# Windowed attention on TensorE: both halves of a pair turned, scored and mixed back to back

### Which function is being tuned?

```python
def attn_layer(x, Wqkv, qs, ksc, Wo):            # x is shift_tokens(x); 16 heads of 64
    q, k, v = heads(split(x @ Wqkv))
    q, k = rotary(l2norm(q) * qs), rotary(l2norm(k) * ksc)
    # windows of 32 queries, each looks at its own 32 keys and the 32 before
    sim = einsum('bhwie,bhwje->bhwij', q, k2) * 8
    attn = softmax(where(mask, -max, sim), -1)
    return einsum('bhwij,bhwje->bhwie', attn, v2) @ Wo

def ffn_layer(x, g, bln, W1, b1, W2, b2):        # x is shift_tokens(x)
    a, gate = split((layernorm(x) * g + bln) @ W1 + b1)
    return a * gelu(gate) @ W2 + b2
# x = x + attn_layer(...); x = x + ffn_layer(...)
```

### What does the change do?

On TensorE a slot went project, turn 0, scores 0, mix 0, turn 1, norm, scores 1, mix 1, with `extra` 0, 1, 2 in between. Now it goes project, turn 0, `extra` 0, turn 1, scores 0 and 1, mix 0 and 1, `extra` 1, norm, `extra` 2. On ScalarE `copy_turned` 1 is moved ahead of the exponentials, both of which come before `inverse_norm`. On VectorE both `center` come before both denominators, on GpSimd both `probabilities` come at the end of the slot. Pieces of the output projection and of the feed-forward part move to other slots, and the wait for the feed-forward weights moves from the head of a pass into `scale_normed`. The number of matmuls and of elementwise operations stays the same.

```diff
--- before.py
+++ after.py
@@ -727,7 +727,7 @@
     NORM_SHIFT = 2.0 ** 30
     PASSES = DEPTH * SEQS
     V_TILES = T // P
-    V_AT = {0: {0: 0}, 1: {0: 1}, 2: {0: 2}, 3: {0: 3}, 4: {0: 4, 2: 5}, 5: {0: 6}, 6: {0: 7}}
+    V_AT = {0: {0: 0}, 1: {0: 1}, 2: {0: 2}, 3: {0: 3}, 4: {0: 4}, 5: {0: 5, 2: 6}, 6: {0: 7}}
     V_MOVES = 16 * (3 * V_TILES - 1)
     QK_MOVES = 16 * 4
     with ExitStack() as ctx:
@@ -948,11 +948,11 @@
                     move_quad(it, 1)
                     if fresh:
                         load_quad(l + 1, 1)
-                    move_values(it, 4)
                     if not first or b >= 1:
                         shift_ffn(it - 1, (b - 1) % SEQS)
                     if b == 0 and not first:
                         load_out(l)
+                    move_values(it, 4)
                     move_values(it, 5)
                     move_values(it, 6)
                     move_quad(it, 2)
@@ -1132,31 +1132,31 @@
 
             def extra(it, h, e, cur, prev, prev2):
 
+                if prev and h == 4 and e == 0:
+                    attention_out(it, 6)
+                    attention_out(it, 7)
+                if prev and h == 5 and e == 2:
+                    variance(it - 1)
                 if cur and e in V_AT.get(h, {}):
                     values(it, h, e, V_AT[h][e])
                 if prev2:
-                    if h == 0 and e != 1:
-                        linear_up(it - 2, e)
-                    if h == 1:
-                        down(it - 2, e)
+                    if h == 0:
+                        (linear_up, down, down)[e](it - 2, (2, 0, 1)[e])
+                    if h == 1 and e == 0:
+                        down(it - 2, 2)
                 if prev:
-                    if h == 2 and e == 2:
-                        attention_out(it, 0)
-                        attention_out(it, 1)
-                    if h == 3:
-                        for k in ((2,), (3, 4), (5,))[e]:
-                            attention_out(it, k)
-                    if h == 4 and e == 0:
-                        attention_out(it, 6)
-                        attention_out(it, 7)
-                    if h == 5 and e == 0:
+                    if 1 <= h <= 3 and e > 0:
+                        attention_out(it, 2 * h - 3 + e)
+                    if h == 4 and e == 2:
                         mean(it - 1)
-                    if h == 5 and e == 2:
-                        variance(it - 1)
                     if h == 6 and e == 2:
                         gate_up(it - 1, 0, it, cur)
-                    if h == 7 and e < 2:
-                        gate_up(it - 1, 1 + e, it, cur)
+                        gate_up(it - 1, 1, it, cur)
+                    if h == 7:
+                        if e == 0:
+                            gate_up(it - 1, 2, it, cur)
+                        else:
+                            linear_up(it - 1, e - 1)
 
             def body(it, cur, prev, prev2):
                 for h in range(SLOTS):
@@ -1167,21 +1167,17 @@
                     if turned:
                         turn(it, h - 4, 0)
                     extra(it, h, 0, cur, prev, prev2)
+                    if turned:
+                        turn(it, h - 4, 1)
                     if scored:
                         scores(it, h - 3, 0)
+                        scores(it, h - 3, 1)
                     if turned:
                         mix(it, h - 4, 0)
+                        mix(it, h - 4, 1)
                     extra(it, h, 1, cur, prev, prev2)
-                    if turned:
-                        turn(it, h - 4, 1)
-                    if h == 0 and prev2:
-                        linear_up(it - 2, 1)
                     if cur:
                         norm(it, h, prev)
-                    if scored:
-                        scores(it, h - 3, 1)
-                    if turned:
-                        mix(it, h - 4, 1)
                     extra(it, h, 2, cur, prev, prev2)
 
             pe.wait_ge(zeroed.sem, 4)
@@ -1267,51 +1263,45 @@
                     scored = prev if h < 3 else cur
                     gelus = h == 7 and prev
                     v = V_AT.get(h, {}) if cur else {}
-                    if mixed:
+                    if mixed and h < 7:
                         copy_mixed(it, h - 5, prev)
+                    if h == 5 and prev:
+                        center_square(it - 1)
                     if h == 6 and prev:
                         inverse_deviation(it - 1)
                     if gelus:
                         act.preload_act_table_set(GELU_SET)
+                        gelu(it - 1, 0)
                     if cur:
                         square_a(it, h)
                     if turned:
                         copy_turned(it, h - 4, 0)
-                    if gelus:
-                        gelu(it - 1, 0)
                     if cur:
                         square_b(it, h)
+                    if 0 in v:
+                        copy_values(it, v[0])
+                    if turned:
+                        copy_turned(it, h - 4, 1)
                     if gelus:
                         gelu(it - 1, 1)
                         gelu(it - 1, 2)
-                        if turned:
-                            copy_turned(it, h - 4, 1)
                         act.preload_act_table_set(EXP_LN_SET)
-                    if 0 in v:
-                        copy_values(it, v[0])
                     if scored:
                         exponential(it, h - 3, 0)
-                    if 1 in v:
-                        copy_values(it, v[1])
-                    if turned and not gelus:
-                        copy_turned(it, h - 4, 1)
-                    if h == 5 and prev:
-                        center_square(it - 1)
+                    if mixed and h == 6:
+                        copy_mixed(it, h - 4, prev)
+                    if scored:
+                        exponential(it, h - 3, 1)
                     if cur:
                         inverse_norm(it, h)
-                    if scored:
-                        exponential(it, h - 3, 1)
                     if 2 in v:
                         copy_values(it, v[2])
 
             act.preload_act_table_set(EXP_LN_SET)
             act.wait_ge(zeroed.sem, 5)
             body(0, True, False, False)
-            act.wait_ge(w2_loaded.sem, w2_loaded.at(1, 0))
             body(1, True, True, False)
             with act.Fori(2, PASSES) as it:
-                act.wait_ge(w2_loaded.sem, layer_loads(w2_loaded, it - 2))
-                act.nop(nofuse=True)
                 body(it, True, True, True)
             body(PASSES, False, True, True)
             body(PASSES + 1, False, False, True)
@@ -1378,6 +1368,8 @@
                 ve.tensor_tensor(cen[:, :], fs[:, :], bank_f[:, :], ALU.subtract).then_inc(cen_ready.sem, 1)
 
             def scale_normed(ft):
+                ve.wait_ge(w2_loaded.sem, layer_loads(w2_loaded, ft))
+                ve.nop(nofuse=True)
                 ve.wait_ge(rstd_ready.sem, rstd_ready.at(ft, 1))
                 ve.scalar_tensor_tensor(out=xn[:, :], in0=cen[:, :], scalar=chan[:, 0:1], in1=rstd[:, :],
                                         op0=ALU.mult, op1=ALU.mult).then_inc(xh_ready.sem, 1)
@@ -1400,40 +1392,39 @@
             def body(it, cur, prev, prev2):
                 for h in range(SLOTS):
                     scored = prev if h < 3 else cur
-                    summed = prev if h < 4 else cur
-                    if summed:
-                        denominator(it, h - 4, 1)
+                    masked_next = scored and (cur or h < 2)
+                    if prev and h == 5:
+                        subtract_mean(it - 1)
                     if cur:
                         rotate_high(it, h)
+                        rotate_low(it, h)
                     if prev2 and h == 0:
-                        gated(it - 2, 0)
-                    if cur:
-                        rotate_low(it, h)
-                    if prev2 and h == 2:
+                        gated(it - 2, 2)
+                    if prev2 and h == 1:
                         finish(it - 2, (it + SEQS - 2) % SEQS)
+                    if prev and h == 4:
+                        residual(it - 1, (it + SEQS - 1) % SEQS)
                     if scored:
                         center(it, h - 3, 0)
-                        if cur or h < 2:
-                            lay_mask(it, h - 2, 0)
-                    if prev2 and h == 0:
-                        gated(it - 2, 1)
-                    if prev and h == 4:
-                        residual(it - 1, (it + SEQS - 1) % SEQS)
-                    if prev and h == 5:
-                        subtract_mean(it - 1)
                     if prev and h == 6:
                         scale_normed(it - 1)
                         add_bias(it - 1)
                     if scored:
-                        if h < 7:
-                            denominator(it, h - 3, 0)
```

(27 more changed lines are left out.)

### What does the profiler show before the change?

One profiled execution on the slowest core, in us unless ns is written; L12 is line 12 of the kernel. 1 busy time (PEld: TensorE's weight loads), 2 busy tenths in 40 slices (PEclk: granted clock), 3 DMA queues, 4 the chain that ended last, 5 costly groups with the idle time before them and its releaser, 6 DMA issues. The chain is left out here.

```text
span 5368.6 us, 114180 instructions
## 1 busy us (share of the span) xinstructions
PE 4950.9 (92%) x35252; PEld 2591.7 (48%) x35252; DVE 4277.4 (80%) x7419; ACT 3360.7 (63%) x5714; POOL 3971.3 (74%) x3460
## 2 busy tenths in 40 slices
PE   7887699999999999999999999999999996888799
PEld 2333355555555555555555555555555552333344
DVE  6999588878888888887888888888888874999665
ACT  4665466766766676666666666676666664655233
POOL 6999578777777777777777777777787862999300
PEclk8999899999999999999999999999999997999899
DMA  2332434344333443334343344334433331222100
GB/s 87 88 84 83 113 100 102 95 103 111 94 97 97 109 105 96 95 100 111 97 102 100 94 113 103 92 95 111 105 95 99 100 79 43 87 83 86 49 8 8
DMA packets 335450, 485.79 MB, mean 90 GB/s; under 512 B 105048, under 2 KB 112716, under 8 KB 335060
## 3 DMA queue, kind: packets, MB, share of 16 engines
q1 hardware_dynamic: 335316, 484.44, 34.9%
HBM read 107.81 MB, written 3.15 MB: 21 GB/s over the span
## 5 line engine op out<-in xcount | busy, mean ns | idle before, releaser
L1488 POOL TENSOR_TENSOR at_qn<-at_t,at_rn 128x512 f32<-128x512 f32 x768 | 962.5, 1275 | 419.9 <-ACT at_rn L1215 252.2
L1223 ACT ACTIVATE at_pr<-at_sc 128x384 f32<-128x384 f32 x768 | 398.0, 518 | 743.7 <-DVE at_sc L1351 743.2
L1495 POOL TENSOR_TENSOR at_pr<-at_pr,at_rden 128x384 f32<-128x384 f32 x768 | 636.5, 829 | 296.0 <-DVE at_rden L1370 295.7
L1050 PEld LDWEIGHTS at_bank_s<-at_qk 64*64 64x64 f32 x12288 | 532.7, 133 | 584.1 <-issue 584.1
L1347 DVE TENSOR_REDUCE at_mx<-at_bank_s 128x4 f32<-128x384 f32 x768 | 420.7, 548 | 461.8 <-PE at_bank_s L1050 456.9
L1050 PE MATMUL at_bank_s<-at_qk 64*64 64x96 f32 x12288 | 678.3, 250 | 0.0
L691 POOL TENSOR_TENSOR s_hc<-s_h,s_csb 128x512 f32<-128x512 f32 x512 | 636.1, 1275 | 46.4 <-DVE s_h L594 32.0
L471 ACT ACTIVATE s_bank_d<-s_delta,s_decay 128x512 f32<-128x512 f32 x512 | 350.8, 689 | 396.1 <-DVE s_h L594 386.0
L1469 POOL TENSOR_TENSOR at_sq<-at_sq 128x512 f32<-128x512 f32 x384 | 487.9, 1271 | 138.6 <-ACT at_sq L1205 137.8
L317 PE MATMUL s_bank_y<-s_hc,ident 128*128 128x512 f32 x1024 | 531.9, 645 | 46.8 <-DVE s_y L550 32.7
L1078 PE MATMUL at_bank_o<-at_pT,at_vals 96*64 96x64 f32 x12288 | 528.6, 228 | 11.0 <-issue 9.1
(11 more groups left out here) (184 smaller groups left out, 9393.8 us busy)
## 6 DMA issues: line engine op xcount, KB each, us to landing
at_qk<-at_qn SPq DMA_DIRECT2D x1536, 128.0 KB, 2.4
at_vals<-at_vtok SPq DMA_DIRECT2D x384, 192.0 KB, 2.6
s_csb<-ssm_rows SPq DMA_DIRECT2D x256, 256.0 KB, 3.2
at_vals<-at_vtok SPq DMA_DIRECT2D x384, 128.0 KB, 2.5
at_vals<-at_vtok SPq DMA_DIRECT2D x288, 64.0 KB, 2.1
s_bsb<-ssm_rows SPq DMA_DIRECT2D x64, 256.0 KB, 4.2
at_xs<-xT SPq DMA_DIRECT2D x48, 128.0 KB, 2.3
at_w_qk<-in_at_w_qkv SPq DMA_DIRECT2D x96, 64.0 KB, 2.1
```

What stands on the lines that cost most here:

```text
L1050: mm = pe.matmul(bank_s[f][rows, i * KB:(i + 1) * KB], qk[rows, r, u, 0, LOOK + c:LOOK + c + QB], qk[rows, r, u, 1, c:c + KB], start=False ...
L1488: pool.tensor_tensor(qn[:, j, half, :], t[:, j, 2 * half, :], rn[:, :], ALU.mult)\
L1495: pool.tensor_tensor(p3, p3, rden[:, f, :].unsqueeze(2).to_broadcast([P, HALF, KB]), ALU.mult)\
```

### How long did it take before?

| what | value |
|---|---|
| median of three runs | 5376.64 us |
| the profiled execution | 5370.4 us, span 5368.6 us |
| mean granted TensorE clock | 0.97 of full speed |
| PE (TensorE matmul) busy | 4950.9 us, 92% |
| DVE (VectorE) busy | 4277.4 us, 80% |
| POOL (GpSimd) busy | 3971.3 us, 74% |
| ACT (ScalarE) busy | 3360.7 us, 63% |

### What was predicted before the run?

TensorE was taken to set the time, through its slot of about 9.3 us, 384 times; up to 146 us saved on shape changes less 69 us given back, net some 77 us less, gave 5300 us (range 5215 to 5390).

### What happened to the run time?

The kernel now needs 3.1% more time.

The changed kernel takes 5537.6 us (median of 4 runs, 5532.74 to 5538.08) beside 5370.79 us of the kernel before in the same measurement: a ratio of 1.0308, 95% interval 1.029 to 1.0326. It is 167 us slower. Its profiled execution has a span of 5536.3 us and a mean granted clock of 0.951.

A forecast was written before the change was run, and what follows sets the result against it.

The forecast's parts named there:

- The step that failed: VectorE and GpSimd: 18 to 20% slack, later probabilities wanted only after the next projection, so few new waits expected.
- The gain: TensorE slots: one round of matmul shape changes instead of two, 0.38 us each, saving up to 384 x 0.38 = 146 us.
- The give-back: TensorE's second turn waits for ScalarE's copy of the first from the shared bank: 0.18 x 384 = 69 us.
- The way to the other side: Softmax chain for both halves reaches turns or copies 0.5 us late per slot: 192 us loss, about 5420 us; slower 0.16.

### Why was the prediction wrong?

The prediction said 5300 us (5215 to 5390); the kernel took 5537.6 us, 167 us more than before and not 77 us less.

**The main cause.** The change also moves the mean of the feed-forward part (`mean`, one full matmul on the shifted tokens `fs`), from behind the projections, the first turn and the values of a slot to the end of the slot before. Its input comes by two DMAs that the queue issues only behind eight others, which take 5.2 us. TensorE follows its fixed order, so all 3.9 us of waiting per pass fall on the engine that sets the time, and its granted clock is 0.50 afterwards. Three runs show it. With the mean put back, together with the subtraction and the square that follow it, and all else of the change kept, the kernel took 5314.9 us, 223 us less than the changed kernel's 5537.6. With the two loads issued ahead of the eight moves it took 5325.4 us, 212 us less. With only the mean and its subtraction moved early in the kernel before, it took 5586.3 us (a single run) beside 5367.0, 219 us more.

**The two parts of it.** With four more matmuls in the standstill, which left the load as late as it was, the kernel took 5455.8 us, 82 us less. In the two slots from the mean on it gained 100 us, and it lost 18 us where the clock fell later in some passes; so the lower clock behind the standstill costs 82 to 100 us. The standstill itself is the other part, 3.0 us a pass more than with the mean put back, or 144 us.

**The step that failed.** The prediction held that the other engines have 18 to 20% slack and expected few new waits. Slack of the engines was the wrong thing to look at. It put the pieces that the change moves between slots at nothing, though each has an input with an arrival of its own. What the runs showed in its place: TensorE's waits rose from 2.1 to 6.6 us a pass, 3.7 us of it at the mean, and with the clock behind them they cost more than the new order won. The signs were in the trace of before. There the mean stood behind the two projections, a turn and the values of its slot; in one pass the load of its weights still waited 0.56 us for `fs`, so that the mean itself was only just in time at 2214.67. The loads of `fs` had been issued at 2211.68 and 2212.22, and the slot's first projection had begun at 2211.66. A mean ahead of this projection could not find its input. The change does issue these loads three moves of the values earlier, but behind the same eight moves of queries and keys: 9.6 us after the head of the slot where it was 10.1.

**The gain was right in kind and put too low.** Going once instead of twice from full weights to 64x64, 96x64 and back was to save 0.38 us a slot, and 0.20 us after what the second turn gives back. A slot with the same work in both kernels took 9.30 us before and 8.91 us after, 0.39 us less, although its second turn waits 0.12 us; one whose second turn doesn't wait went from 10.13 to 9.63 us, 0.50 us less. So a round is worth 0.50 us and not 0.38. Both sizes on this side made the forecast too cautious; the missing term decided.

**The give-back was a little too high.** It was put at 0.18 us in each slot, 1.4 us a pass, for the second turn that waits for the copy of the first. The wait is 0.12 us in three of the eight slots and 0.6 us in one (27.3 us in 43 passes), 1.0 us a pass. In the other four it doesn't come, as more or other matmuls stand between the two turns.

**The way to the other side** that the prediction named, the longer chain of the softmax, did not decide: both runs that keep it and mend only the mean's wait are faster than the kernel before, with ratios of 0.99 (0.9883 to 0.9917) and 0.9919 (0.9903 to 0.9936).

**The sum per pass**, from the traces: 8 x 0.50 = 4.0 us saved, if all slots save what those two do; 3 x 0.12 = 0.4 us given back; waits of TensorE of 6.6 us where they were 2.1, 4.5 more; 2.1 us for the clock. That is 3.0 us more, or 144 us over 48 passes, beside 167 us measured; what the other 23 us are is open. With the mean put back, TensorE still waits about 1.1 us a pass at the second gate matmul (`gate_up` 1, moved by the change to the end of slot 6), for ScalarE to read `bank_n`, and 0.4 us at the values moved to the end of slot 5. The kernel before has neither wait, and no run took them out; they are a part of why 52 us were won and not more.

By the Trainium skill, page TensorEngine Tiling (Array Packing), section Key Properties, a change of tiling mode drains TensorE; the 0.39 and 0.50 us of the two pairs of equal slots are in line with that, as three of six changes between the shapes of a slot are gone, though no run changed the modes alone.

### What carries over to other kernels?

When a change reorders an engine that works in order, write down for each moved piece when its input arrives, and if it comes by DMA, what stands ahead of it in that queue; 5.2 us of other issues made one matmul the most costly wait of the kernel. A wait on TensorE can have a second price in the clock afterwards: here the waits of 3.9 us cost more than half as much again (82 to 100 us beside 144). If a large reordering loses, look for the one new wait in the list of waits before giving the idea up: here one matmul put back, with the two operations that follow it, turned 3.1% slower into 1% faster.

### What did the runs show of the hardware that was not expected?

Useless matmuls made the kernel faster: 4 x 48 more of them and 82 us less, as the clock stayed at its upper level behind the mean. The lower level also came in passes without any wait of TensorE for a DMA, in 7 of 36 passes of the kernel with the loads of the shifted tokens issued first. There, behind waits of 0.80 and 1.10 us close together, a matmul group took 1.84 us where the same one took 1.08 us a pass later, though its waits were the same (the granted clock was 0.50 from 2126 to 2128 us):

```profile
2123.10 1.08 PE L1113 MATMUL at_bank_f<-at_xn,at_w 128*114 128x512 f32 x2 [0.80 <-DVE at_xn L1379]
2125.28 1.84 PE L1113 MATMUL at_bank_n<-at_xn,at_w 128*114 128x512 f32 x2 [1.10 <-ACT at_rn L1207]
...
2203.34 1.08 PE L1113 MATMUL at_bank_f<-at_xn,at_w 128*114 128x512 f32 x2 [0.80 <-DVE at_xn L1379]
...
2205.53 1.08 PE L1113 MATMUL at_bank_n<-at_xn,at_w 128*114 128x512 f32 x2 [1.10 <-ACT at_rn L1207]
```

What tells the two passes apart is open.
